# Reordering the head of a state-space stage, the expert products and the first loads of a three-part kernel

### Which function is being tuned?

```python
x = x + 0.5 * ffn(layernorm(x))          # top 2 of 32 experts, F = 512, capacity 615
x = x + mamba_layers(layernorm(x))       # 2 layers, DI = 256, 16 states, L = 512
x = x + 0.5 * ffn(layernorm(x))          # same weights as the first
# ffn: softmax(xt @ gate_w + gate_b), top 2, slot = running count of the expert
#      he = gelu(xe @ w1 + b1);  ye = he @ w2 + b2;  rows weighted and added back
# mamba, each layer:
xc, z = split(layernorm(x) @ in_w)
xc = silu(causal_conv4(xc) + cb)
dt, Bm, Cm = split(xc @ xp_w);  dt = softplus(dt @ dtp_w + dtp_b)
h_t = exp(dt_t * A) * h_(t-1) + dt_t * xc_t * B_t;   y_t = sum_n C_t[n] * h_t[n]
x = x + ((y + xc * Dp) * silu(z)) @ out_w
```

### Which lines change?

In the routing, up to four loads of X are issued before any fill; fills start with the five of the first slot table and then go three at a time. In the first mixture the scalars of the layer norm (reciprocal root and shift) move from GpSimd, which used a power, to VectorE, which takes 13 small chained steps. The routing loop is unrolled in full. In the experts, the products with w2 of expert e-1 are placed between the products with w1 of expert e. In the state-space stage the tables of places change: both convolution products (3 and 4) are made at the head of the unit before the first state, the later products one state earlier, the gate one state later, the project one state earlier, the mask and GpSimd's pieces one state earlier, the evictions up to two states earlier.

```diff
+        XA = 4
+        x_loaded = [sem(f"x_loaded{i}") for i in range(XA)]
...
+                per = -(-(len(fills) - 5) // (NCH - 3))
+                fill_with = {c: fills[5 + (c - 3) * per:5 + (c - 2) * per] for c in range(3, NCH)}
+                fill_with[2] = fills[:5]
...
+                    for c in range(1, XA):
+                        load_x(c)
+                    if f == 0:
+                        sp.wait_ge(zeros_ready, 3)
+                    for c in range(2, NCH):
+                        if f == 0:
+                            for dst, z, src, filled in fill_with[c]:
+                                sp.dma_start(dst[z], src[:]).then_inc(filled, 16)
...
+                        if c + 2 >= XA and c + 2 < NCH:
+                            load_x(c + 2)
...
+                    def token_scalars(c, j, par):      # VectorE, first mixture only
+                        ch.step(v.tensor_scalar(ve, mv[:, par, :, 1], EPS, None, ALU.add))
+                        ch.step(v.tensor_scalar(half_bits[:, par], ve.bitcast(I32), 1, None, ALU.arith_shift_right))
+                        ch.step(v.tensor_scalar(guess[:, par], half_bits[:, par], -1.0, float(0x5f3759df),
+                                                ALU.mult, ALU.add))
+                        for it in range(3):
+                            ch.step(v.tensor_tensor(q, src, src, ALU.mult))
+                            ch.step(v.scalar_tensor_tensor(q, q, -0.5, ve, ALU.mult, ALU.mult))
+                            ch.step(v.scalar_tensor_tensor(y, q, 1.5, src, ALU.add, ALU.mult))
+                        ch.step(v.scalar_tensor_tensor(nmr[:, par], mv[:, par, :, 0], -1.0, y, ALU.mult, ALU.mult))
...
-                        if within(c, 2):
+                        if mix is not None and within(c, 2):
                             token_scalars(c + 2, j + 1, par)      # GpSimd
...
+                    BETWEEN = {1: (0, 1), 2: (2, 3), 3: (4,)}
...
                             ins.then_inc(h_ready, 1)
+                            if k == 2 and within(e, 1):
+                                transposes(e + 1, *after(jj, q))
+                            if k in BETWEEN and not (isinstance(e, int) and e == 0):
+                                results(e - 1, *((jj, q - 1) if q else (jj - 1, RO - 1)), BETWEEN[k])
...
+                        if not (isinstance(e, int) and e == 0):
+                            add_bias(e - 1, (q - 1) % RO)
...
-    MAKE_AT = {0: (3,), 1: (4,), 4: (5,), 6: (6, 7)}
-    PROJECT_AT = 3
-    LOST_AT, MASK_AT, SUM_AT = 10, 11, 12
-    EVICT_AT = {4: (0,), 5: (1, 2), 7: (3,), 8: (4,), 10: (5,), 12: (6, 7)}
+    MAKE_AT = {3: (5,), 5: (6, 7)}
+    GATE_AT, PROJECT_AT = 2, 2
+    LOST_AT, MASK_AT, SUM_AT = 9, 10, 11
+    EVICT_AT = {4: (0,), 5: (1, 2), 6: (3,), 7: (4,), 9: (5,), 10: (6, 7)}
...
-                    if n == 8:
+                    if n == 7:
                         silus(v, q, w)
+                    if n == 9:
+                        store_bc(v, q)
                     if n == 10:
-                        store_bc(v, q)
-                    if n == 12:
                         exp_part(v)
                         log_part(v)
...
-                        if n == 9 and tail:
+                        if n == 8 and tail:
                             evict_residual(u - 1)
...
-                        if n == 1 and tail:
+                        if n == GATE_AT and tail:
                             gate(u - 1, 1 - par)
...
                     product(v, q, w, 2)
+                    evicted(v, 1)
+                    product(v, q, w, 3)
+                    evicted(v, 2)
+                    product(v, q, w, 4)
```

More of the change, by code:

```diff
@@ L124, in load_w2 @@
             sp.dma_start(w2[:, par], w["w2"][e].rearrange("(k p) d -> p k d", p=P)).then_inc(w2_loaded[par], 16)
-        x_loaded = [sem("x_loaded0"), sem("x_loaded1")]
+        XA = 4
+        x_loaded = [sem(f"x_loaded{i}") for i in range(XA)]
         r_loaded = [sem("r_loaded0"), sem("r_loaded1")]
@@ L138, in emit_moe @@
         pool_rln = sem("pool_rln")
+        newton = sem("newton")
         zeros_ready = sem("zeros_ready")
@@ L208, in emit_moe @@
             neg_mean = sb1("neg_mean", [P, 2, CT])
+            half_bits = sb1("half_bits", [P, 2, CT], I32)
+            guess = sb1("guess", [P, 2, CT], I32)
+            ysq = sb1("ysq", [P, 2, CT])
+            NEWTON_STEPS = 13
             if f == 0:
@@ L221, in emit_moe @@
                          + [(xe_fill[1], z, empty, xe_filled[1]) for z in range(5)])
-                per = -(-len(fills) // (NCH - 1))
-                fill_with = {c: fills[(c - 1) * per:c * per] for c in range(1, NCH)}
+                per = -(-(len(fills) - 5) // (NCH - 3))
+                fill_with = {c: fills[5 + (c - 3) * per:5 + (c - 2) * per] for c in range(3, NCH)}
+                fill_with[2] = fills[:5]
             if mix is not None:
@@ L234, in emit_moe, with steps @@
                 r_nmr = sb1("r_nmr", [P, 2, CT])
[L236 to L244, removed]
+            def steps(step):
+                for c in range(NCH):
                     step(c, c // 2, c % 2)
@@ L253, in _ @@
                 def _(sp):
[L254 to L259, removed]
-                        if c >= 2:
[L261 to L271, removed]
@@ new lines, in load_x, with load_r @@
+                    def load_x(c):
+                        if c >= XA:
+                            own_wait(sp, spare_s, x_seen, c - XA + 1)
+                        sp.dma_start(X[:, c * CT:(c + 1) * CT, :], x_v[c]).then_inc(x_loaded[c % XA], 16)
+                    def load_r(c):
+                        if c >= 2:
+                            own_wait(sp, spare_s, r_seen, c - 1)
+                        sp.dma_start(R[:, c * CT:(c + 1) * CT, :], r_v[c]).then_inc(r_loaded[c % 2], 16)
+                    if mix is not None:
+                        load_r(0)
@@ new lines, in _ @@
+                    load_x(0)
+                    sp.dma_start(gate_w[:], w["gate_w"]).then_inc(gw_loaded, 16)
+                    sp.dma_start(gate_b[:], w["gate_b"].partition_broadcast(P)).then_inc(gb_loaded, 16)
+                    if mix is not None:
+                        sp.dma_start(nw_b[:], nw.partition_broadcast(P)).then_inc(nwb_loaded, 16)
+                        sp.dma_start(nb_b[:], nb.partition_broadcast(P)).then_inc(nwb_loaded, 16)
+                        load_r(1)
+                    for c in range(1, XA):
+                        load_x(c)
@@ L272, in _ @@
+                    if f == 0:
+                        sp.wait_ge(zeros_ready, 3)
+                    for c in range(2, NCH):
+                        if f == 0:
                             for dst, z, src, filled in fill_with[c]:
                                 sp.dma_start(dst[z], src[:]).then_inc(filled, 16)
+                        if mix is not None:
+                            load_r(c)
+                        if c + 2 >= XA and c + 2 < NCH:
+                            load_x(c + 2)
@@ L333, in _ @@
                     normalise(0, 0)
-                    steps(act.Fori, step)
+                    steps(step)
                 @block.tensor
@@ L381, in statistics @@
                     def statistics(src, st, dst, st_done, done, used, c, j, par):
-                        if not (isinstance(j, int) and j == 0):
+                        if used is not None and not (isinstance(j, int) and j == 0):
                             own_wait(dve, spare_d, used, 4 * c - 4)
@@ L391, in statistics @@
                         ins.then_inc(done, 1)
+                    def token_scalars(c, j, par):
+                        if not (isinstance(j, int) and j == 0):
+                            own_wait(dve, spare_d, xn_ready, c - 1)
+                        own_wait(dve, spare_d, mv_done, c + 1)
+                        ch = Chain(dve, newton, NEWTON_STEPS * c)
+                        ve, y, q = var_eps[:, par], rstd[:, par], ysq[:, par]
+                        ch.step(v.tensor_scalar(ve, mv[:, par, :, 1], EPS, None, ALU.add))
+                        ch.wait()
+                        ch.step(v.tensor_scalar(half_bits[:, par], ve.bitcast(I32), 1, None, ALU.arith_shift_right))
+                        ch.wait()
+                        ch.step(v.tensor_scalar(guess[:, par], half_bits[:, par], -1.0, float(0x5f3759df),
+                                                ALU.mult, ALU.add))
+                        ch.wait()
+                        for it in range(3):
+                            src = guess[:, par].bitcast(F32) if it == 0 else y
+                            ch.step(v.tensor_tensor(q, src, src, ALU.mult))
+                            ch.wait()
+                            ch.step(v.scalar_tensor_tensor(q, q, -0.5, ve, ALU.mult, ALU.mult))
+                            ch.wait()
+                            ch.step(v.scalar_tensor_tensor(y, q, 1.5, src, ALU.add, ALU.mult))
+                            ch.wait()
```

(53 more changed lines are left out.)

### What does the profiler show before the change?

How to read it: one execution, slowest core, us unless ns; L and a number is a source line. 1 busy time by engine, 2 the same in 40 slices (tenths; PEclk the granted TensorE clock), 3 DMA queues, 4 the chain that set the end, 5 groups by cost and what they waited for, 6 DMA issues and landing times. The chain is left out here.

```text
span 3360.8 us, 35775 instructions
## 1 busy us (share of the span) xinstructions
PE 2329.5 (69%) x8112; PEld 1243.4 (37%) x8112; DVE 2311.3 (69%) x3939; ACT 1660.2 (49%) x2484; POOL 2294.0 (68%) x1493
## 2 busy tenths in 40 slices
PE   2318998057787887877877878878778612279991
PEld 1206776023333332333333333333333212157770
DVE  4522111649999999999999999999999966411114
ACT  2313232356666676676666666766666433223320
POOL 4764656237778778778787787787787747745661
PEclk9999999568899998998999999989999955589995
DMA  8613333724444544444444444444444432033335
GB/s 292 191 41 112 97 101 84 200 84 144 148 157 143 156 154 140 159 148 151 153 153 146 155 147 156 153 143 155 145 155 150 133 98 92 22 81 103 100 95 156
DMA packets 402337, 452.92 MB, mean 135 GB/s; under 512 B 47588, under 2 KB 253088, under 8 KB 399968
## 3 DMA queue, kind: packets, MB, share of 16 engines
q1 hardware_dynamic: 361632, 420.75, 40.8%
q0 software_dynamic: 30720, 24.63, 2.7%
q10 hardware_dynamic: 9856, 6.29, 0.6%
HBM read 375.18 MB, written 88.83 MB: 138 GB/s over the span
## 5 line engine op out<-in xcount | busy, mean ns | idle before, releaser
L1336 POOL TENSOR_TENSOR Hst<-Hst,Cb 128x1024 f32<-128x1024 f32 x512 | 1200.9, 2355 | 397.3 <-DVE Hst L1269 392.8
L1434 PE MATMUL Y_a<-Hst,ident 128*128 128x512 f32 x2048 | 1060.0, 661 | 349.5 <-POOL Hst L1336 349.5
L1269 DVE TENSOR_TENSOR_SCAN Hst<-dA,DBX 128x512 f32<-128x512 f32 x1024 | 1188.3, 1201 | 1.3 <-ACT dA L1204 1.3
L1434 PEld LDWEIGHTS Y_a<-Hst,ident 128*128 128x128 f32 x2048 | 408.3, 208 | 961.7 <-POOL Hst L1336 530.5
L1264 DVE TENSOR_TENSOR DBX<-DTX,Bb 128x512 f32<-128x512 f32 x1024 | 652.7, 684 | 19.0 <-issue 11.7
L1204 ACT ACTIVATE dA<-dt,lt 128x511 f32<-128x511 f32 x1024 | 656.9, 711 | 14.5 <-ACT dblT L1129 13.4
L731 POOL DMA_INDIRECT y_rows<-ye,rows_out x320 | 392.6, 1227 | 305.7 <-DVE ye L712 227.7
L681 ACT ACTIVATE hT<-H,b 128x615 f32<-128x615 f32 x256 | 198.0, 774 | 437.0 <-PE H L656 436.8
L530 POOL DMA_INDIRECT xe_slots<-xn,sidx x256 | 257.4, 1005 | 109.5 <-issue 96.8
L666 PE MATMUL Y<-w,hT 128*128 128x128 f32 (+1 forms) x2560 | 301.5, 277 | 27.8 <-ACT hT L681 27.8
L656 PE MATMUL H<-xeT,w 128*128 128x512 f32 (+1 forms) x1024 | 299.2, 444 | 8.8 <-ACT hT L681 6.8
(11 more groups left out here) (137 smaller groups left out, 2464.1 us busy)
## 6 DMA issues: line engine op xcount, KB each, us to landing
Bb<-bc_rows SPq DMA_DIRECT2D x512, 256.0 KB, 3.7
Cb<-bc_rows SPq DMA_DIRECT2D x512, 256.0 KB, 3.4
w<-in_w SPq DMA_DIRECT2D x128, 256.0 KB, 2.9
xe_slots<-empty SPq DMA_DIRECT2D x10, 1983.4 KB, 24.0
xe<-xe_slots SPq DMA_DIRECT2D x64, 258.0 KB
yk<-y_rows SPq DMA_DIRECT2D x32, 512.0 KB, 6.3
y_rows<-zeros SPq DMA_DIRECT2D x8, 1024.0 KB, 14.5
r_head<-r SPq DMA_DIRECT2D x32, 256.0 KB, 3.7
```

The lines of the kernel that those rows point to most:

```text
L1269: v_.tensor_tensor_scan(H[:, n % RH, h, :], dA[:, n % RA, h, :], DBX[:, h, :], 0.0, ALU.mult, ALU.add).then_inc(scanned, 1)
L1336: g_.tensor_tensor(H[:, n % RH], H[:, n % RH], Cb[:, s, :].unsqueeze(1).to_broadcast([P, EH, L]), ALU.mult).then_inc(h_times_c, 1)
L1434: ins = mm(Y[:, h, :], ident[:], H[:, n % RH, h, :], start=False, stop=(n == NST - 1))
```

### How long did it take before?

| what | value |
|---|---|
| time, median of 3 | 3364.59 us (3363.74 to 3364.8) |
| the profiled execution, time / span | 3362.53 us / 3360.8 us |
| busy over the span: PE, DVE, POOL, ACT | 69%, 69%, 68%, 49% |
| 1000 to 1700 us (state-space stage): PE, DVE, ACT, POOL busy | 566.15, 662.75, 467.39, 552.75 us |
| POOL, state times C, L1336 | mean 2355 ns |
| PE, one matmul of a state's sum, L1434 (four for a state at 512 columns, as the profile counts them) | mean 661 ns of one record, 1.88 us for x4 |
| 300 to 500 us (experts): PE busy | 191.07 us |
| first routing: first scatter on POOL starts | 53.98 us |
| first routing: 200 to 240 us, busy on PE, DVE, ACT / POOL | 0.00 / 27.99 us |
| first scatter pieces, L530, 0 to 280 us | 128 pieces, 126.8 us busy, 53.4 us idle between them |

### What did the forecast say?

The state-space stage takes most time, bound by a ring through GpSimd, TensorE and ScalarE; TensorE bounds the experts, GpSimd's scatters the first routing. Terms +22, -21 and -25 us sum to -24 us: 3340 us, range 3290 to 3378.

### What happened to the run time?

The edit cost 1.6% of the run time.

The changed kernel takes 3422.24 us (median of four runs, 3410.89 to 3424.35), the kernel before 3364.70 us beside it: a ratio of 1.0164, 95% interval 1.0142 to 1.0187. It is slower by 58 us. The profiled execution took 3424.35 us, its span is 3422.6 us.

The account below looks back on a forecast made before the run.

Parts of the forecast that it names:

- What bounds a unit of the state-space stage: State-space stage: VectorE is 95% busy, but a ring through GpSimd, TensorE and ScalarE closes each unit.
- The reordering of the ring, +22 us: State-space stage: GpSimd +2.36 us, TensorE about -1.8, dA behind the log perhaps +0.2; +0.7 us for 31 units.
- The gate's later place, "removes waits that only hand their time to the mask": State-space stage: moving the gate later removes waits whose time only passes to the mask; no separate gain or cost.
- The strongest way to end slower: State-space stage: mask, one state earlier, waits with dA behind the log; 2.5 us per unit, +78 against -46, 3396 us.
- The experts, -21 us: Experts, bound by TensorE: mixing removes the 0.34 us wait for the last gelu in each 9.97 us, at 62 places.
- The first routing, -25 us: First routing: scalars leaving GpSimd give -21 us or somewhat less; first scatter some 6 us earlier; together -25 us.
- Second routing: no change: Second routing: the change was forecast to leave its time as it was.

### Why was the prediction wrong?

The forecast was 24 us faster, 3340 us with a range of 3290 to 3378; the kernel became 58 us slower, 3422 us. The main cause is one wait: in the changed kernel ScalarE's eviction of z, and behind it TensorE's convolution products, wait for the gate (VectorE's product of y and silu(z), which reads the old z that the eviction overwrites). VectorE reaches the gate only eight states behind the mask. TensorE stood idle for 76.9 us in front of the convolutions, where before it stood for 0.0. With z evicted into a tile of its own, so that the eviction waits for nothing, and every other part of the change kept, the kernel took 3319.5 us, 103 us less. With the gate put back after state 1 alone it took 3330.4 us, 92 us less.

**What bounds a unit of the state-space stage: right.** The forecast said that not the 95% busy VectorE but a ring through GpSimd, TensorE and ScalarE closes a unit, and that VectorE's waits at the mask and the gate only show it. The Trainium skill, Perfetto Trace Analysis, section "Identifying Performance Opportunities", says to take the engine with the highest occupancy as the bottleneck and optimize it first (it judges TensorE by other measures). In this stage that would be VectorE, and the runs go against it: its work is the same in all kernels (1188 to 1189 us of scans), while the time moved by 116 us with the order alone. What the same page says next, to look at that engine's gaps and find the semaphore behind them, is what found the cause.

**The reordering of the ring, +22 us: right for what it counted.** It took 2.36 us for one more state on GpSimd behind its first long subtraction of a unit, less 1.8 us for one sum fewer on TensorE in front of products 6 and 7 (those of dt), and added some for dA behind the logarithm. The traces have these terms. The table cuts a unit at the start of the mask, at TensorE's first product of the head (the end of the old unit's sums) and at product 6, in us, as means over the 30 units behind the first:

| kernel | mask to end of the sums | to product 6 | to the next mask | unit |
|---|---|---|---|---|
| before | 23.4 | 28.7 | 9.4 | 61.5 |
| changed | 25.5 | 30.4 | 9.4 | 65.4 |
| changed, gate after state 1 | 25.5 | 27.3 | 9.4 | 62.2 |
| changed, z evicted into a tile of its own | 25.5 | 27.0 | 9.4 | 62.0 |

GpSimd's part grew by 2.15 us (forecast 2.36, and some for dA), and without the wait TensorE's shrank by 1.63 (forecast 1.8). A unit grew by 0.5 us with z in a tile of its own and by 0.8 with the gate back after state 1; the forecast was 0.7. In time, the new order then costs 13 us and 24 us over the old one (3319.5 and 3330.4 against 3306.3, the changed kernel with the state-space stage as before). One run that moved the mask and GpSimd's pieces back by a state broke the pairing of ScalarE's logarithm with VectorE's mask, so that each unit waited for dA (150.4 us in the stage), and took 3410.4 us.

**The gate's later place, "removes waits that only hand their time to the mask": wrong, and this is the step that failed.** The wait of VectorE at the gate did vanish (46.5 us to 0). But the forecast looked at what the gate waits for, and not at who waits for the gate; it put the late gate at nothing. Two of the change's moves put VectorE's gate further behind the mask: the mask went one state up and the gate one state down, six states became eight, of 3.42 us each. So the convolutions started 30.7 us or more behind the mask, while the way through GpSimd and TensorE alone brings them to 28.7, as the kernel with z in a tile of its own shows. In the unit shown, TensorE ended the old unit at 1084.15 us, the mask had been at 1058.61, and the gate came at 1089.18, 30.6 us behind the mask; before it was 23.9 us behind, 2.2 of them spent waiting for TensorE. With the old order and only the gate moved the kernel took 3380.4 us, 15 us more than before, and all the other moves without the gate's cost 24 us. Together they cost 116.

**The strongest way to end slower: right in sign, short in size, wrong in cause.** It named 3396 us, from a mask and dA waiting behind the logarithm. The waits for dA came to 10.4 us in the stage, and the wait for the gate was most of the rest.

**What made it larger than the wait.** The wait alone is 76.9 us of the 103 that z in a tile of its own gave back. After a wait of 3.52 us the convolutions began at a granted clock of 0.50, the lower level of 1.2 GHz, and took 10.05 us, and after a wait of 1.80 us they ran at 1.00 and took 7.14. Their mean over the stage was 641 ns with the wait and 599 ns without, which is 512 x 42 ns = 21.5 us; 76.9 and 21.5 make 98.4. The Trainium skill, TensorE: Matmul & The Clock Gate, section "HAM oscillation — how this bites in real kernels", tells of a kernel in which TensorE waited for DMA between bursts, long enough that each next burst started at the lower clock. Nine of this kernel's ten waits of 3.2 us and more agree, here for an engine instead of a DMA; one of 3.34 us left the clock at 1.00, and so did the twenty of 1.8 us.

**The experts, -21 us: right mechanism, half the size.** It priced only the 0.34 us that the profile called a wait for the last gelu, read in two of the last experts of the mixture. Most experts before took 10.1 us with a wait of 0.42 us or more, and the waits of both mixtures together are 27.8 us, not 21. Against those last experts one went from 9.97 to 9.28 us, 0.69 us: from the transposes to the next product the time fell by 0.50 us, so the wait was worth more than its idle record, and the finer mixing of the pieces took 0.2 more. Both expert stretches together gained 48.8 us.

**The first routing, -25 us: mis-sized.** It gained 9.5 us. The first scatter, forecast 6 us earlier, started at 54.39 us instead of 53.98: it waits for five fills of 2 MB, and DMA had little room to bring them sooner (its engines were 91% busy from 10 to 54 us before and 94% after). Taking the scalars from GpSimd was forecast at 3.9 us for each of six chunks; they stood in five gaps between scatters, at 3.4 us each, so 17 us. And that was partly eaten by a new wait of 6.37 us for ScalarE's rows, which waited for scatters to land. "Second routing: no change" held, with -1.7 us.

Outside the state-space stage, then, the change is good: with that stage as before the kernel took 3306.3 us, 59 us faster than the kernel before.

### What carries over to other kernels?

When a piece of work is moved in an engine's order, ask first who waits for it, through reused buffers too, and measure its distance from the last point of the ring that sets the pace. Two moves that cost 15 and 24 us alone cost 116 together, because in sum they made a second way round longer than the first. A wait that is there only because a buffer is overwritten early can be taken away with a tile of its own. And places at which two engines do matching work (here the logarithm and the mask) belong together: moving one of them by a state cost 80 us.

### What did the runs show of the hardware?

- TensorE's granted clock after a wait differed within one kernel and one code. After each of twenty waits of 1.7 to 1.8 us the sixteen convolution matmuls ran at 1.00 and took 7.1 us. After nine of ten waits of 3.2 to 4.7 us they ran at 0.50 at first or soon after, and took 8.7 to 10.1 us; after one of 3.34 us they ran at 1.00 and took 7.14. So a slip of 1.7 us in the gate cost 4.6 us in the unit shown (68.6 against 64.0).
- An idle record of 0.34 us between two groups of matmuls undercounted what the change of group cost: starts moved together by 0.50 us when the wait was gone.
- Thirteen small chained VectorE steps (128x8) took 0.17 us each and started 0.20 us apart, 2.6 us for the chain, about what GpSimd needed for its four (1.67 us of it for the power).
